# Second-layer keys and values projected in the first attention, loads and step order rearranged (two-layer transformer block, 8 cores)

### Which function is being tuned?

```python
x = x + attention_rel(layernorm(x), ctx)     # relative positions (33 classes) on keys and on values
x = x + expert_ffn(layernorm(x))             # router, argmax over 4 experts, W1[e] (256x1024), gelu, Wo, layer norm
x = x + attention_causal(layernorm(x), ctx)  # keys and values again from ctx, mask
x = x + bit_linear(layernorm(x))             # rounded activations times ternary weights
# attention_rel:
logits = q @ k.T + einsum('bhqd,qkd->bhqk', q, rel_k)
w = softmax(logits)
y = w @ v + einsum('bhqk,qkd->bhqd', w, rel_v)
# attention_causal: k = ctx @ Wk.T, v = ctx @ Wv.T need only ctx, which is an input
```

### What does the change do?

Keys1 becomes the first step of the table and values1 moves to pair 10; both use other PSUM banks. The load pack x is split into m and w; v and r are loaded ahead of the rel windows, b1_parts behind the last weight readback. The band is written to HBM from ScalarE's queue. GpSimd issues the experts, the first part of late and the first row as soon as their memory is free, and wf and the rest after the first tile's readback. The readback of half 0 is put just before the writes of half 1. Scores 14 and 15 stand ahead of band_T 0, and band_T 1 ahead of router 0. What zeroes e_scr is now v1, zeroed by VectorE at the start.

```diff
-    "x": dict(mx_plus=2 * P, mx_minus=2 * P, wv0=C * D, vrow_a=D, vrow_b=D),
+    "m": dict(mx_plus=2 * P, mx_minus=2 * P),
+    "w": dict(wv0=C * D, vrow_a=D, vrow_b=D),
...
     "v": dict(wk1=C * D, wv1=C * D),
...
-LATE_PACK = dict(wo0=C * D, wq1=C * D, wo1=C * D, wb=C * D, wr=C * E)
+LATE_PACK = dict(wo0=C * D, wr=C * E, wq1=C * D, wo1=C * D, wb=C * D)
+LATE_FIRST = C * D + C * E
...
+    keys1 0
     scores 0
-    scores 1, values0 0
-    scores 2, probs_T 0
+    scores 1
+    scores 2, values0 0
     scores 3
-    scores 4, sums 0
-    scores 5
-    scores 6, probs_T 1, probs_T 2, probs_T 3
-    scores 7, inverse 0, probs_T 4, probs_T 5, weigh 0, probs_T 6, sums 1
-    scores 8
-    scores 9, inverse 1, probs_T 7
-    scores 10, unload 0
-    scores 11
+    scores 4, probs_T 0
+    scores 5, sums 0, probs_T 1
+    scores 6
+    scores 7
+    scores 8, probs_T 2, probs_T 3
+    scores 9
+    scores 10, values1 0, inverse 0, sums 1
+    scores 11, probs_T 4, probs_T 5
     scores 12
-    scores 13, probs_T 8, probs_T 9, weigh 1, band_T 0, probs_T 10, unload 1, probs_T 11
-    scores 14, sums 2, rel_v 0, weigh 2, inverse 2, out0 0, ffn_stats 0, probs_T 12
-    scores 15, keys1 0, ffn_in 0, probs_T 13, probs_T 14, unload 2, sums 3, router 0, probs_T 15, values1 0, experts 0, weigh 3, inverse 3
-    up 0, band_T 1, unload 3, up 1, rel_v 1, up 2, out0 1, up 3, gelu 0, ffn_stats 1
-    up 4, ffn_in 1, up 5, router 1, up 6, experts 1, ffn_out 0, up 7, down 0, l1_stats 0
-    up 8, gelu 1, down 1, up 9, up 10, up 11, l1_in 0
-    up 12, gelu 2, gelu 3, l1_q 0, up 13, up 14
-    scores 16, up 15
-    scores 17, down 2
-    scores 18, ffn_out 1, l1_stats 1, down 3, probs_T 16, probs_T 17, probs_T 18
+    scores 13
+    scores 14, weigh 0, unload 0, probs_T 6, probs_T 7
+    scores 15, inverse 1, probs_T 8, weigh 1, probs_T 9, band_T 0, sums 2, probs_T 10, sums 3
+    unload 1, probs_T 11, rel_v 0, inverse 2, probs_T 12, out0 0, ffn_stats 0, probs_T 13, probs_T 14
+    weigh 2, probs_T 15, ffn_in 0, band_T 1, unload 2, router 0, unload 3, weigh 3, inverse 3
+    experts 0, rel_v 1, gelu 0, up 0, out0 1, up 1, up 2, ffn_stats 1, up 3
+    ffn_in 1, up 4, up 5, router 1, up 6, experts 1, up 7, down 0, ffn_out 0
+    down 1, gelu 1, l1_stats 0, up 8, gelu 2, up 9, up 10, b1 0, l1_in 0
+    up 11, up 12, l1_q 0, up 13
+    scores 16
+    scores 17, gelu 3, up 14, up 15
+    scores 18, ffn_out 1, down 2, down 3, probs_T 16, probs_T 17
     scores 19
-    scores 20, l1_in 1, sums 4
+    scores 20, probs_T 18, l1_stats 1
     scores 21, probs_T 19
-    scores 22, inverse 4, l1_q 1, probs_T 20, probs_T 21
-    scores 23
-    scores 24, unload 4, probs_T 22, weigh 4, probs_T 23, sums 5
+    scores 22, weigh 4, l1_in 1, sums 4
+    scores 23, inverse 4, probs_T 20, l1_q 1, probs_T 21, sums 5, probs_T 22, unload 4
+    scores 24, probs_T 23
     scores 25
-    scores 26, inverse 5
-    scores 27, unload 5, probs_T 24, sums 6, weigh 5, probs_T 25
-    scores 28
+    scores 26
+    scores 27, inverse 5
+    scores 28, probs_T 24, unload 5, weigh 5, probs_T 25, sums 6
     scores 29
-    scores 30, probs_T 26, probs_T 27
-    scores 31, out1 0, inverse 6, probs_T 28, weigh 6, probs_T 29, x3_stats 0, probs_T 30, probs_T 31, sums 7, unload 6, inverse 7
-    weigh 7, unload 7, quantise 0, out1 1, x3_stats 1, bit 0, quantise 1, bit 1, finish 0, finish 1
+    scores 30
+    scores 31, probs_T 26, probs_T 27, out1 0, inverse 6, x3_stats 0, probs_T 28, probs_T 29, weigh 6
+    sums 7, probs_T 30, unload 6, probs_T 31, inverse 7, unload 7, weigh 7, quantise 0, out1 1
+    x3_stats 1, bit 0, quantise 1, bit 1, finish 0, finish 1
 """
 ORDER = [(step, int(n)) for step, n in (entry.split() for entry in ORDER_TABLE.replace("\n", ",").split(",") if entry.strip())]
...
-        K1_BANK, V1_BANK = 2, 0
+        K1_BANK, V1_BANK = SIDE_B, SIDE_A
...
-            sp.wait_ge(k0_zeroed[0], 1)
-            for u in range(T):
-                sp.dma_start(skewed(e_scr[u], JB, WIN + 1), k0[:, 0, 0:2, :]).then_inc(scr_zeroed, 16)
-            for n in ("k", "c"):
+            def zero_scratch(u):
+                sp.dma_start(skewed(e_scr[u], JB, WIN + 1), v1[:, 0, :, :].rearrange("p h d -> p (h d)")).then_inc(scr_zeroed[u], 16)
+            sp.wait_ge(v1_zeroed, 1)
+            zero_scratch(0)
+            for n in ("c", "k", "m"):
                 load_pack(n)
             sp.dma_start(const_mem[:, P:], consts[:, P:]).then_inc(const_loaded, 16)
-            load_pack("x")
+            zero_scratch(1)
+            for n in ("w", "v", "r"):
+                load_pack(n)
             sp.dma_start(b1_sb[:, :], b1.rearrange("e (c i) -> (e c) i", i=E * I // P)).then_inc(b1_loaded, 16)
 
...
             for u in range(T):
-                sp.wait_ge(band_copied, u + 1)
-                sp.wait_ge(tail_made, u + 1)
-                sp.dma_start(skewed(e_scr[u]), band[:, u, :, :, :].rearrange("p o j h -> p o (j h)")).then_inc(band_written[u], 16)
                 sp.wait_ge(zeros_made, u + 1)
-                sp.wait_ge(scr_zeroed, 16 * T)
+                sp.wait_ge(scr_zeroed[u], 16)
                 sp.wait_ge(band_written[u], 16)
                 for g, queries, keys in windows(u, 0):
                     sp.dma_start(rel[u][queries, :, keys, :].rearrange("p o k h -> p o (k h)"), window(e_scr[u], g)).then_inc(rel_loaded[u], 16)
-            load_pack("v")
-            load_pack("r")
-            sp.dma_start(late_mem[:, :], late).then_inc(late_loaded, 16)
             for u in range(T):
                 sp.dma_start(mask_u8[:, u, :], tile(mask, u)).then_inc(mask_loaded, 16)
-            sp.wait_ge(b1_zeroed, 1)
-            for i in range(PARTS):
-                sp.wait_ge(b1_split, 2 * i + 1)
-                sp.dma_start(b1_parts[ROWS * i:ROWS * i + E, :], b1_cut[:, i, :]).then_inc(b1_ready, 16)
             for step, u in ORDER:
                 if step == "unload" and u < 2 * T:
 
                     t, half = u // 2, u % 2
+
+                    def band_back(half):
+                        sp.wait_ge(w_written[t], 16 * RG * (half + 1))
+                        sp.dma_start(band[:, t, half, :, :].rearrange("p j h -> p (j h)"),
+                                     bass.AP(w_scr[t].tensor, half * SCR * H8, [[(WIN + 1) * H8, P], [1, JB * H8]])).then_inc(band_loaded[t], 16)
+                    if half == 1:
+                        band_back(0)
                     sp.wait_ge(exped, RG * (u + 1))
                     for g, queries, keys in windows(t, MARGIN - key0[t]):
                         sp.dma_start(window(w_scr[t], g, half, 1), probs0[t][queries, half:half + 1, keys, :].rearrange("p o k h -> p o (k h)")).then_inc(w_written[t], 16)
-                    sp.wait_ge(w_written[t], 16 * RG * (half + 1))
-                    sp.dma_start(band[:, t, half, :, :].rearrange("p j h -> p (j h)"),
-                                 bass.AP(w_scr[t].tensor, half * SCR * H8, [[(WIN + 1) * H8, P], [1, JB * H8]])).then_inc(band_loaded[t], 16)
-                    if u == 2 * T - 1:
-
-                        sp.wait_ge(k1_ready, 1)
-                        sp.wait_ge(k1_zeroed, 1)
-                        for r in range(RG):
-                            own = slice(ROWS * r, ROWS * (r + 1))
-                            sp.dma_start(k1[own, r, :, :], k1_plain[own, :, :]).then_inc(k1_spread, 16)
+                    if half == 1:
+                        band_back(1)
+                elif step == "keys1":
+                    sp.wait_ge(k1_ready, 1)
+                    sp.wait_ge(k1_zeroed, 1)
+                    for r in range(RG):
+                        own = slice(ROWS * r, ROWS * (r + 1))
+                        sp.dma_start(k1[own, r, :, :], k1_plain[own, :, :]).then_inc(k1_spread, 16)
+                elif step == "b1":
+                    sp.wait_ge(b1_zeroed, 1)
+                    for i in range(PARTS):
+                        sp.wait_ge(b1_split, 2 * i + 1)
+                        sp.dma_start(b1_parts[ROWS * i:ROWS * i + E, :], b1_cut[:, i, :]).then_inc(b1_ready, 16)
                 elif step == "finish":
                     sp.wait_ge(out_ready, u + 1)
                     sp.dma_start(tile(out, u), N2[:, u, :]).then_inc(stored, 16)
@@ -439,12 +449,26 @@
             pool.wait_ge(xn_ready, T)
             Gp.memset(rel0[:, :, :, :], 0.0).then_inc(zeros_made, 1)
             Gp.memset(rel1[:, :, :, :], 0.0).then_inc(zeros_made, 1)
-            Gp.memset(v1[:, :, :, :], 0.0).then_inc(v1_zeroed, 1)
             Gp.memset(k1[:, :, :, :], 0.0).then_inc(k1_zeroed, 1)
+
+            def load_expert(e):
...
+            pool.wait_ge(pack_loaded["r"], 16)
+            Gp.tensor_tensor(dv[:, :, :].rearrange("p a b -> p (a b)"), setup("dv_plus"), setup("dv_minus"), ALU.subtract).then_inc(pool_consts, 1)
+            Gp.tensor_tensor(mxv[:, :, :].rearrange("p a b -> p (a b)"), setup("mxv_plus"), setup("mxv_minus"), ALU.subtract).then_inc(pool_consts, 1)
```

(87 more changed lines are left out.)

### Where does the old version spend its time?

The page is one execution under the profiler, slowest core; times in us unless marked ns, Lnnn a source line. Parts: engine busy times, 40 slices in busy tenths (PEclk is TensorE's granted clock), DMA queues, the critical chain, the costliest instruction groups (busy, mean ns, idle before and its releaser), DMA issues.

```text
span 152.9 us, 2835 instructions; the slowest of 8 cores (145.4 to 152.9 us)
## 1 busy us (share of the span) xinstructions
PE 128.1 (84%) x994; PEld 112.2 (73%) x994; DVE 80.9 (53%) x326; ACT 61.9 (40%) x181; POOL 36.3 (24%) x49
## 2 busy tenths in 40 slices
PE   7499898929898059989999999999999959999722
PEld 7297686827786059878899998899998739896400
DVE  5512677883599225475403323071522688769783
ACT  3213139983468613353040201002008757798200
POOL 6699920005000516250000520013000120000110
PEclk9956999995999758999999999999999999999975
DMA  6699495898554299944200053000000000000001
GB/s 93 189 263 291 133 219 118 153 298 268 134 214 139 13 254 343 423 175 114 71 4 2 0 159 116 4 0 0 4 0 0 0 0 0 4 4 0 4 0 69
DMA packets 7625, 16.34 MB, mean 107 GB/s; under 512 B 1724, under 2 KB 3900, under 8 KB 7484
## 3 DMA queue, kind: packets, MB, share of 16 engines
q1 hardware_dynamic: 5964, 10.14, 25.8%
q0 software_dynamic: 1504, 5.90, 11.6%
q10 hardware_dynamic: 144, 0.13, 0.2%
HBM read 13.01 MB, written 2.87 MB: 104 GB/s over the span
## 4 chain that ended last, share of the span: by engine, by line
PE 36%; DMA 24%; DVE 14%; ACT 10%; issue 9%; SPq 5%; POOL 1%; DVEq 0%; ACTq 0%
PE PS L821 23%; DMA w_scr<-w 7%; DMA const_mem<-in_consts 6%; ACT rel L549 5%; PE PS L1007 5%; DMA wf_mem<-in_wf 4%; ACT w L549 3%; DMA rel<-e_scr 3%; SPq L407 3%; DVE sm L671 3%; PE PS L898 2%; DMA band<-w_scr 2%; DMA e_scr<-band 2%; PE PS L925 2%; PE PS L961 1%
## 5 line engine op out<-in xcount | busy, mean ns | idle before, releaser
L549 ACT ACTIVATE rel<-sm,mx 128x256 f32<-128x256 f32 (+1 forms) x48 | 24.8, 549 | 12.2 <-DVE mx L671 12.2
L431 POOL TENSOR_TENSOR rs<-rs,minus_half 128x1 f32<-128x1 f32 x10 | 5.9, 594 | 72.3 <-DVE rs L601 72.1
L671 DVE CUSTOM_DVE_ANT_0 sm<-PS,rel 128x256 f32<-128x256 f32 x32 | 18.0, 611 | 3.0 <-issue 3.0
L898 PE MATMUL PS<-k,q 128*128 128x256 f32 x64 | 16.5, 400 | 0.4 <-DVE mx L671 0.4
L821 PE MATMUL PS<-w,w_mem 128*128 128x128 f32 x128 | 15.9, 278 | 0.0
L821 PE MATMUL PS<-rel,w_mem 128*128 128x128 f32 x128 | 15.7, 278 | 0.0
L821 PEld LDWEIGHTS PS<-rel,w_mem 128*128 128x128 f32 x128 | 14.9, 192 | 0.4
L821 PEld LDWEIGHTS PS<-w,w_mem 128*128 128x128 f32 x128 | 14.9, 192 | 0.2
L898 PEld LDWEIGHTS PS<-k,q 128*128 128x128 f32 x64 | 12.3, 204 | 2.3 <-DVE mx L671 0.8
L925 PE MATMUL PS<-const_mem,rel 128*128 128x128 f32 x80 | 12.7, 292 | 1.1 <-ACT wt L509 1.0
L671 DVE CUSTOM_DVE_ANT_0 sm<-PS,mask_add 128x256 f32<-128x256 f32 (+1 forms) x32 | 9.8, 352 | 7.1 <-issue 6.2
(11 more groups left out here) (157 smaller groups left out, 216.1 us busy)
## 6 DMA issues: line engine op xcount, KB each, us to landing
w_mem<-in_w POOLq DMA_DIRECT2D x4, 1024.0 KB, 11.0
rel<-e_scr SPq DMA_DIRECT2D x8, 158.0 KB, 3.6
late_mem<-in_late SPq DMA_DIRECT2D x1, 1028.0 KB, 11.1
wf_mem<-in_wf POOLq DMA_DIRECT2D x1, 1024.0 KB, 6.2
w_mem<-in_pack_x SPq DMA_DIRECT2D x1, 768.0 KB, 10.4
e_scr<-band SPq DMA_DIRECT2D x2, 384.0 KB, 3.3
band<-w_scr SPq DMA_DIRECT2D x4, 192.0 KB, 2.9
w_mem<-in_pack_r SPq DMA_DIRECT2D x1, 640.0 KB, 8.7
```

Source lines behind the costliest of these rows:

```text
L431: Gp.tensor_tensor(rs[:, n:n + 1], rs[:, n:n + 1], minus_half[:, :], ALU.pow).then_inc(rs_ready, 1)
L549: ins = A.activation(dst, sm[:, n % S_RING, i, 0:nk], ACT.Exp, bias=mx[:, a, h:h + 1], scale=-1.0, accum_out=sums[:, a, h:h + 1])
L671: ins = V.tensor_tensor_reduce(out=sm[:, n % S_RING, i, 0:nk], in0=bank(n % S_RING)[:, i * S:i * S + nk], in1=added, scale=1.0, scalar=3.0 ...
L898: ins = TE.matmul(bank(n % S_RING)[:, i * S:i * S + nk], q, k, start=True, stop=True)
```

### What were the times without the change?

| what | value |
|---|---|
| time, median of 3 runs | 156.75 us (154.59 to 167.15) |
| the profiled execution | 155.17 us, span 152.9 us on core 1 (cores 145.4 to 152.9 us) |
| busy on core 1 | TensorE 84%, VectorE 53%, ScalarE 40%, GpSimd 24% |
| mean granted TensorE clock | core 1 0.925, others 0.949 to 0.977 |
| const_mem, behind other loads | issued 5.12, landed 14.09 us |
| first band to e_scr, then rel back | 14.71 to 17.6 us, 17.67 to 23.72 us |
| pack v (wk1, wv1), r, late: issue | 26.41, 26.88, 27.35 us |
| experts: issue of the first, of the other three | 37.64 us, from 52.00 us |
| first step up | 73.35 us |

### Did it help?

Run time went up by 2.8%.

The changed kernel takes 158.17 us (median of 4 runs, 157.41 to 159.46), the kernel before 155.93 us in the same comparison: a ratio of 1.028, 95% interval 1.018 to 1.038. It is slower. Every time in this document is the median of all runs, while a ratio leaves out runs disturbed by a lower clock, so it can differ from the quotient of two medians. The profiled execution took 158.15 us, with a span of 156.4 us on core 2.

What follows compares the result with a forecast made beforehand. TensorE bounds the kernel from the band's first transpose to the second attention. 3.8 + 5 + 0.4 - 1 - 1.5 - 0.5 gives about 6 to 7 us gained, plus some clock: 149.5 us, range 144.5 to 154.5.

Steps and rivals of the forecast that it cites:

- Band_T 1 ahead of the router: Second tile's band_T 1 now precedes the router, so the first step up waits for tile 1's trip: 0.5 us lost.
- The wait of 5.7 us ahead of band_T 0: TensorE's wait for the band read back from HBM: 5 of 5.7 us recovered by an earlier trip and scores 14, 15.
- Packs v and r: 1.15 MB now ahead of the rel windows in one queue: 1 to 2 us charged to the start of the scores.
- 3.8 us of keys1 and values1: Two steps of 1.89 us each move from TensorE's full stretch to where it has slack: 3.8 us off the path.
- the full stretch: TensorE's work after the band wait, almost without a gap until the second attention: full at 18.00 of 18 us.
- the 0.4 us put down for wf: wf was waited for only briefly, so loading it early gains 0.4 us.
- Issuing the writes ahead of the readback: In the queue, issuing writes ahead of the readback changes nothing, since nothing lies between them.
- The second attention: Paced by VectorE and ScalarE, it was to keep its length.
- The 1 us charged for ScalarE's copies: ScalarE's copies move with keys1 and values1 and cost the first attention about 1 us.
- The way to the other side: Early packs and experts delay rel windows 4 us, stretch both trips; band_T 1 stalls TensorE: 158 us. Slower over 2%: 0.06.

### Why was the prediction wrong?

The forecast was 149.5 us, faster by about 4%; measured were 158.17 us against 155.93, a ratio of 1.028, so slower. The main cause is one that the sum left out. The change issues three bulk loads (wf, rows 1 to 4, the rest of late: 2.3 MB) when the first tile's weights have been read back, and so about 2 us before the second tile's last weight writes go out (54.67 against 56.94 us on the slowest core). Those writes and the readback behind them are a short dependent trip through HBM, and TensorE now stands and waits for it. With these three loads alone put behind the last writes, and nothing else altered, the kernel took 148.83 us, 9.3 us less. That this lies beside the forecast is in part luck, since other terms of the sum failed too.

- **Band_T 1 ahead of the router: priced at 0.5 us.** The forecast let the first product with the experts (step up) wait for the second tile's trip at almost no cost. This is the step that failed. The time from the issue of the last writes to their readback's issue was 11.6 us on average (3.4 us with the loads moved), and TensorE idled 4.1 us ahead of band_T 1, up to 6.45 us. Then it ran on at half clock. From band_T 0 to the first up the changed kernel needs 24.1 us, with the loads moved 15.4 us: 5.7 us more up to band_T 1, and 3.0 us more behind it. Of the 5.7 us, 4.1 are that wait; another 1.1 are a longer wait ahead of rel_v 0, where a copy on VectorE took 2.4 us beside GpSimd's issuing and addition, and 0.55 us with the loads moved.
- The order of the steps has its share: these loads do part of their harm because a step in front of the products with the experts needs the trip. With band_T 1 and rel_v 1 put back behind the first two of those products, and the loads left where they collide, the kernel took 154.92 us.
- **The wait of 5.7 us ahead of band_T 0: 5 us of it recovered, since the trip starts sooner and the experts are through in time.** This failed in three ways. The wait was 5.68 us on the slowest core, but 3.0 us on average over the cores of the kernel before. The trip did not start sooner: the first weight writes went out at 34.7 us on average, before at 34.2 us, because the late start of the scores took up what moving the b1 transfers gave. And the experts, 4.2 MB, one issued at about 28 us and three at about 32 to 33 us, were not through: the first four weight writes were landed 9.5 us after their issue, and band_T 0 started at 54.3 us on average, 2.7 us later than before. With packs v and r behind the first rel windows and the three late loads behind the last writes, the first writes took 13.0 us; with the experts, the first part of late and the first row held back behind them as well, they took 3.3 us, and band_T 0 started at 48.0 us. So it was these loads that held it. But they then met the second trip, and the kernel was at 154.73 us.
- **Packs v and r: 1 to 2 us at the start.** The size was wrong, 4.5 us (27.8 against 23.3 us for the first score), and the place in the sum too. With the two packs behind the first rel windows the start came back and the kernel still took 157.76 us: the weight writes went out earlier and then waited for the same experts' loads. With the experts out of the way, the early start was worth 3.1 us (154.73 against 157.85 us).
- **3.8 us of keys1 and values1 leave the full stretch.** Right, as far as the traces show. With the late loads moved, the work from band_T 0 to the first transposes of the second attention took 58.6 us, before the change 64.6 us. The 6.0 us fit 3.8 for keys1 and values1, about 1.8 for scores 14 and 15, which now stand ahead of it, and the 0.4 us put down for wf; no run moves one of them alone. In the changed kernel this gain lies under the 8.7 us lost in the same stretch.
- **Issuing the writes ahead of the readback changes nothing.** The traces agree: before and after, the queue holds the readback of a tile's first half and right behind it the writes of its second (45.02 and 45.40 us before, 45.21 and 45.59 us after).
- The second attention kept its length, as forecast, within 1 us. The 1 us charged for ScalarE's copies was not measured by itself.
- The way to the other side was named with the right time, 158 us, and the right symptom, TensorE waiting ahead of band_T 1; but it blamed the early packs and the experts. The loads issued right ahead of the second trip were priced only as a gain of 0.4 us for wf.

SyncE's queue and GpSimd's are different queues, and it did not help the writes. The Trainium skill, DMA: Bandwidth & Descriptors, section Issuing engines are not separate DMA queues, says that transfers started by different engines run on the same 16 DMA engines and interleave. The traces agree as far as they go: 11.6 us beside the other queue's loads, 3.4 us without them. How the two were interleaved packet by packet was not looked at.

What stays open: which of the three loads does most of the harm, since only all three were moved; how much of the 9.3 us is the transfers and how much the copy on VectorE; and whether any place for the experts avoids both trips.

### What carries over to other kernels?

Price a short transfer that something waits for by what else is in flight when it is issued, from whatever queue; here the bulk loads issued "as soon as their memory is free" landed on top of it, and it took 11.6 us in place of 3.4. List the dependent trips through HBM on the critical path, and gate each bulk load on the end of the trip in front of it, if it can still arrive in time: wf, issued at 54.67 us, was first used at 98.5 us. And before a wait is counted as gain, follow it on all cores and to what releases it: here a start 4.5 us earlier was worth 0.4 us by the medians while the experts' loads set the moment of the first readback.

### What did the runs show of the hardware?

- Four weight writes of 79 KB each were landed 3.1 to 3.5 us after the issue of the first when little else moved, and 8.6 to 13.0 us after it beside megabyte loads from another engine's queue (means over the cores of each kernel).
- A wait of 6.45 us cost TensorE about 3.7 us more behind it, at a granted clock of 0.50 and then 0.65 until 81.4 us (core 2 of the changed kernel). The Trainium skill, TensorE: Matmul & The Clock Gate, section HAM oscillation — how this bites in real kernels, tells of the same pattern, a wait for data followed by products at the low clock; this trace agrees, with its 0.50 behind the wait and 1.00 in the run without it.
- A copy of 128x128 fp32 on VectorE took 2.36 to 2.38 us on all 8 cores of the changed kernel, where GpSimd issued loads and then added 128x512 fp32. With the loads moved, the copy beside the same addition took 1.07 us and the next one, behind it, 0.56 us.
